# Zero bf16 matmuls in TensorE's waits of three stages of a fused Perceiver

### What does this kernel compute?

```python
x = x + L2_xattn(layernorm(x), ctx_512, Wq, Wkv_expand, Wout)     # x2: 16 heads of 16, causal softmax
x = x + L2_attn(layernorm(x), W_in, W_gate, b_gate, rms_w, W_out) # m2
x = x + L2_ffn(layernorm(x), gate_w, w13, w2, sw13, sw2)          # f2: top 6 of 16 experts and a shared one
# layernorm
m, v = mean(x), var(x); (x - m) / sqrt(v + 1e-5)
# m2, the body between its two products
xp = x @ W_in.T; i, f, o, c_t = split(xp @ W_gate.T + b_gate)
c = f * c + exp(i) * tanh(c_t)                                    # sigmoid on f and o, a scan over the sequence
h = o * tanh(c * rsqrt(mean(c * c) + 1e-6) * rms_w)
```

### What was edited?

A new helper issues n matmuls of a zero 128 x 128 weight with a zero 128 x 512 operand, both bf16, into a PSUM bank whose content nobody needs at that time. They are put in front of TensorE's waits: between the steps of the LayerNorm of x2, m2 and f2 (6, 6 and 8 of them), in x2 before the waits for the exponentials (4), for the copied probabilities (1) and for the scaled output (2), and in m2 before the waits for the inverse roots (3) and for the hidden state (2). The zeros are written once by VectorE at the start. The norm's one wait becomes five, each for a further step of the same norm.

```diff
+    def warm(self, pe, n, bank):
+        for _ in range(n):
+            pe.matmul(self.PS[:, bank, :], self.zeros[:, 0:P], self.zeros[:, :], start=True, stop=True)
...
+    g.zeros = g.sb("zeros", [P, 512], BF16)
...
 class LayerNorm:
     def tensor(self, pe):
-        pe.wait_ge(s["normed"], self.k + 1)
+        if self.counts:
+            g.warm(pe, self.counts[0], self.bank)
+            pe.wait_ge(s["aggr"], 3 * k + 1)
+            g.warm(pe, self.counts[1], self.bank)
+            pe.wait_ge(s["aggr"], 3 * k + 3)
+            g.warm(pe, self.counts[2], self.bank)
+            pe.wait_ge(s["rstd"], k + 1)
+            g.warm(pe, self.counts[3], self.bank)
+        pe.wait_ge(s["normed"], k + 1)
...
 class Attention:
+        self.idle = 4 if r == 2 else 0
+        self.ln = LayerNorm(g, counts=(1, 2, 2, 1) if r == 2 else None) ...
...
             g.fill_tensor(pe, self.group + ".scores")
+        g.warm(pe, self.idle, 0)
         pe.wait_ge(s["exped"], r + 1)
...
         g.carry(pe, self.total, self.kept, self.resid)
+        g.warm(pe, self.idle // 4, 0)
         pe.wait_ge(s["p_kept"], r + 1)
...
         mm.then_inc(s["weighed"], 1)
+        g.warm(pe, self.idle // 2, 0)
         pe.wait_ge(s["normed"], r + 1)
...
 class Experts:
+        self.s, self.ln = g.ex, LayerNorm(g, counts=(3, 2, 2, 1) if r else None)
...
 class NormedMemory:
+        self.g, self.ln = g, LayerNorm(g, counts=(1, 2, 2, 1))
...
         mm.then_inc(s["meaned"], 1)
+        g.warm(pe, 3, 1)
         pe.wait_ge(s["rooted"], 1)
...
         mm.then_inc(s["meaned"], 1)
+        g.warm(pe, 2, 1)
         g.carry(pe, self.total, self.kept)
```

More of the change, by code:

```diff
@@ L91, with __init__ @@
 class LayerNorm:
-    def __init__(self, g, src=None, keep=None, affine=None, turn=True):
+    def __init__(self, g, src=None, keep=None, affine=None, turn=True, bank=2, counts=None):
         self.g, self.k, self.affine, self.turn = g, g.norms, affine, turn
@@ L99, in __init__ @@
         self.xn = g.xn if keep is None else keep
+        self.bank, self.counts = bank, counts
         g.turns += turn
@@ L124, in tensor @@
     def tensor(self, pe):
-        g, s = self.g, self.s
-        pe.wait_ge(s["normed"], self.k + 1)
+        g, s, k = self.g, self.s, self.k
+        if self.counts:
[7 more added lines that the diff above has]
+        pe.wait_ge(s["normed"], k + 1)
         for c in range(2):
@@ L175, in __init__ @@
         self.kbank, self.vbanks = (5, (3, 4)) if self.own else (6, (7, 4)) if r == 0 else (6, (7, 6))
-        self.ln = LayerNorm(g) if not self.own or heads == 16 else None
+        self.ln = LayerNorm(g, counts=(1, 2, 2, 1) if r == 2 else None) if not self.own or heads == 16 else None
         g.adds += 1
@@ L1131, in __init__ @@
         self.chunks = [(c, min(P, width - c)) for c in range(0, width, P)]
-        self.s, self.ln = g.ex, LayerNorm(g)
+        self.s, self.ln = g.ex, LayerNorm(g, counts=(3, 2, 2, 1) if r else None)
         self.p = g.scratch(name + "_p", [P, E])
@@ L1305, in __init__ @@
     def __init__(self, g):
-        self.g, self.ln = g, LayerNorm(g)
+        self.g, self.ln = g, LayerNorm(g, counts=(1, 2, 2, 1))
         self.xp, self.IG, self.FG, self.OG, self.CG, self.CS = [
@@ L1648, in setup @@
     g.C, g.E, g.q3sum = g.sb("fold_C", [HQ, 2, 2, DC]), g.sb("fold_E", [P, 2, DC]), g.sb("q3_sums", [P, 6])
-    g.s = sems(nc, "g", "added ctx_copied")
+    g.s = sems(nc, "g", "added ctx_copied zeroed")
     g.total = g.X[:, :], None, False
@@ L1753, in _ @@
                     g.feed.place(group)
+                pe.wait_ge(g.s["zeroed"], 1)
                 g.feed.wait(pe, "start")
@@ L1792, in _ @@
             def _(v):
+                v.memset(g.zeros[:, :], 0.0).then_inc(g.s["zeroed"], 1)
                 g.feed.wait(v, "start")
```

### What does the profiler show before the change?

One profiled execution on the slowest core, in us unless ns is written; L12 is line 12 of the kernel. 1 busy time (PEld: TensorE's weight loads), 2 busy tenths in 40 slices (PEclk: granted clock), 3 DMA queues, 4 the chain that ended last, 5 costly groups with the idle time before them and its releaser, 6 DMA issues.

```text
span 414.0 us, 5055 instructions; the slowest of 8 cores (409.0 to 414.0 us)
## 1 busy us (share of the span) xinstructions
PE 342.6 (83%) x1877; PEld 248.8 (60%) x1878; DVE 158.5 (38%) x342; ACT 136.9 (33%) x368; POOL 40.9 (10%) x45
## 2 busy tenths in 40 slices
PE   2888599899898796579999887868999999976632
PEld 2566369688676424434665765845777897854411
DVE  3711832276343462441322213126751103434335
ACT  1126352313562542222541322322223326620221
POOL 1039940000000100000000000010000000001010
PEclk9998558899999689559999957676999659998956
DMA  7943278762000897005877967002889200000000
GB/s 158 233 132 80 77 220 208 257 173 69 0 2 0 271 235 258 2 0 209 268 243 236 284 142 256 0 2 68 256 265 272 87 2 0 2 0 0 2 0 13
DMA packets 27319, 51.54 MB, mean 124 GB/s; under 512 B 4734, under 2 KB 16736, under 8 KB 26784
## 3 DMA queue, kind: packets, MB, share of 16 engines
q1 hardware_dynamic: 27160, 51.21, 43.4%
q10 hardware_dynamic: 136, 0.02, 0.0%
HBM read 51.07 MB, written 0.13 MB: 124 GB/s over the span
## 4 chain that ended last, share of the span: by engine, by line
PE 72%; DVE 13%; ACT 8%; DMA 3%; issue 3%; POOL 1%; SPq 1%; POOLq 0%; DVEq 0%; ACTq 0%
PE PS L369 34%; PE PS L1169 6%; PE PS L805 3%; PE PS L701 3%; PE PS L708 2%; PE PS L698 2%; DMA s_sim<-s_sim 2%; PE PS L275 2%; PE PS L840 2%; PE PS L780 2%; PE PS L874 2%; ACT x_D L721 2%; PE PS L1162 2%; DVE at_Kbd L319 1%; PE PS L256 1%
## 5 line engine op out<-in xcount | busy, mean ns | idle before, releaser
L369 PE MATMUL PS<-ring_stream,xnT 128*128 128x352 f32 (+1 forms) x136 | 57.0, 566 | 0.0
L122 POOL TENSOR_TENSOR ln_rstd<-ln_var_eps,consts 128x1 f32<-128x1 f32 x13 | 7.2, 550 | 333.7 <-DVE ln_var_eps L112 333.7
L369 PEld LDWEIGHTS PS<-ring_stream,xnT 128*128 128x128 f32 x136 | 27.5, 207 | 20.7 <-issue 15.0
L721 ACT ACTIVATE x_D<-PS 64x128 f32<-64x128 f32 x64 | 17.3, 270 | 48.4 <-PE PS L708 28.5
L1169 PE MATMUL PS<-ring_stream,at_PT 128*128 128x256 f32 (+1 forms) x118 | 28.0, 379 | 0.0
L1286 DVE SCALAR_TENSOR_TENSOR f_h<-PS,f_p,f_sg 128x176 f32<-128x176 f32 (+1 forms) x24 | 11.7, 515 | 35.2 <-PE PS L369 35.1
L972 DVE TENSOR_REDUCE la_nmx<-PS 128x2 f32<-128x514 f32 x16 | 10.9, 683 | 35.9 <-PE PS L805 35.9
L1169 PEld LDWEIGHTS PS<-ring_stream,at_PT 128*128 128x128 f32 (+1 forms) x118 | 21.3, 190 | 2.3
L701 PE MATMUL PS<-ring_fold 64*96 64x64 f32 x128 | 21.1, 295 | 0.0
L1205 ACT ACTIVATE f_sg<-PS 128x352 f32<-128x352 f32 (+1 forms) x17 | 9.0, 527 | 35.1 <-PE PS L369 31.4
L701 PEld LDWEIGHTS PS<-ring_fold 64*96 64x96 f32 x128 | 16.2, 193 | 7.1 <-issue 7.1
(11 more groups left out here) (299 smaller groups left out, 620.0 us busy)
## 6 DMA issues: line engine op xcount, KB each, us to landing
ring_stream<-in_f1stream SPq DMA_DIRECT2D x24, 512.0 KB, 4.9
ring_stream<-in_f2stream SPq DMA_DIRECT2D x18, 352.0 KB, 5.0
ring_stream<-in_x1wide SPq DMA_DIRECT2D x8, 448.0 KB, 8.7
ring_stream<-in_f2stream SPq DMA_DIRECT2D x9, 384.0 KB, 4.9
ring_fold<-in_x1down SPq DMA_DIRECT2D x16, 160.0 KB, 3.5
ring_fold<-in_x3down SPq DMA_DIRECT2D x16, 160.0 KB, 5.2
ring_stream<-in_f0stream SPq DMA_DIRECT2D x4, 512.0 KB, 8.6
ring_wide<-in_x3wide SPq DMA_DIRECT2D x16, 128.0 KB, 4.1
```

The lines of the kernel that those rows point to most:

```text
L369: mm = pe.matmul(out, lhsT, rhs, start=(n == 0), stop=(n == len(pairs) - 1))
L721: a.activation(self.Dm[at:at + DC, new // 2, h * P:(h + 1) * P], ps[h * DC:(h + 1) * DC, self.AT_D:self.AT_D + P], ACT.Copy)
```

### How long did it take before?

| | |
|---|---|
| time, median of 3 runs | 420.13 us (415.83 to 430.04) |
| the profiled execution's own time | 416.06 us |
| span of the profile, slowest core | 414.0 us (cores 409.0 to 414.0) |
| mean granted TensorE clock, cores | 0.835 to 0.849 |
| TensorE busy | 342.6 us, 83% |
| VectorE, ScalarE, GpSimd busy | 158.5, 136.9, 40.9 us |
| chain that ended last | TensorE 72%, VectorE 13%, ScalarE 8% |

### Faster or slower?

The kernel now needs 2.7% less time.

The changed kernel takes 407.37 us (406.96 to 419.57, median of 4 runs), the kernel before, in 4 runs beside it, 424.68 us (415.83 to 430.04). The ratio is 0.9732, with a 95% interval of 0.9684 to 0.978: faster by 2.7%. Both kernels have runs in which some cores are disturbed and slower, and these are left out of every ratio here, so a ratio doesn't always match the medians.

What follows compares the result with a forecast made beforehand. TensorE was taken as the bound, much of it at 1.2 GHz. A 7 us gain less 2.2 us cost gave about 5 us off the undisturbed 416 us: 411 us likeliest, range 404 to 419 us.

Steps and rivals of the forecast that it cites:

- 7 us of gain: x2, m2's gates and f2's first products: 1, 2.5 and 3.5 us expected from work returning to full clock.
- 2.2 us of cost: Norms of x2 and m2: twelve zero products at 0.23 us, less 0.5 us, come on the chain.
- the likeliest case: Whole kernel: a time within 2% of the kernel before, chance 0.62; faster by over 2% had 0.30.
- Zeros in bf16 raise the clock: All filled waits, x2 to f2: zero products would raise TensorE's clock, the assumption behind the 7 us gain.
- the other side: All filled waits: zeros don't raise the clock, 32 products run twice as long, 6 us on the chain; 422 us.
- m2's gates and f2's first products give 2.5 and 3.5 us.: Dense work behind idle time that zeros fill: 2.5 of 3.1 us and 3.5 of 5.3 us gained.
- x2 gives 1 us of 6, as zeros will not hold the clock through the folding units.: x2's low stretch, mostly folding units: zeros before and behind won't hold the clock there, so 1 of 6 us.
- The six ahead of x2's transposes and the six of m2 cost 2.2 us on the chain, as a folding unit fills those waits.: Norms of x2 and m2: x2's gap is only 0.21 us, m2's alike, so twelve products add 2.2 us.
- the ceiling's 14.5: Three low-clock stretches, x2 to f2's first products: 28.9 us busy would save 14.5 us at full clock.

### Why was the prediction right in direction and range, and short in size?

The forecast was 411 us, range 404 to 419: 7 us of gain, out of the 14.5 us that the work done at half clock would save at full clock, less 2.2 us of cost. Measured are 407.37 us and a ratio of 0.9732 (0.9684 to 0.978); the likeliest case was given as within 2%, and the kernel is 2.7% faster. The slowest core's span went from 414.0 to 405.6 us, 8.4 us; the net gain had been put at 5. (The cost's own sum, 12 x 0.23 - 0.5, is 2.26.)

**The main cause** is that zero products with real work in them keep TensorE's clock at 2.4 GHz in waits that had let it fall to 1.2 GHz. In the kernel before, three stretches from x2 to f2's first products had a granted clock of 0.50 or 0.51, with 28.9 us of TensorE's work in them; in the changed kernel it is 1.00 from x2's start to f2's end on six of eight cores, and on the other two it fell for 10.2 and 3.4 us in all. With every zero product cut from 512 columns to 16, and as many instructions and waits, m2's 22.1 us and the experts' 39.8 us came back on six cores and the ratio was 1.0098 (1.0008 to 1.0188). The Trainium skill, page "TensorE: Matmul & The Clock Gate", Part 1, says that the throttled clock is the default and that activity releases it; by that rule the cut products should do next to nothing, and the trace agrees: in m2's gates the clock was 0.51 with 16 columns and 1.00 with 512.

**"Zeros in bf16 raise the clock" (the other side was that they don't, 422 us).** Right as far as the forecast needed it: with operands of nothing but zeros the clock is 1.00 through all three stretches on six of eight cores. Whether they also bring back one that has fallen wasn't told apart.

**"m2's gates and f2's first products give 2.5 and 3.5 us."** Right in mechanism. m2's 32 gate records take 3.84 instead of 6.21 us, the whole of m2 22.1 to 18.3 us. f2's first eight records take 2.61 instead of 5.04 us, the experts 39.8 to 37.9 and the norm with its transposes 3.3 to 3.0. Together 6.0 us at the median core, costs paid, where 6.0 had been put ahead of the costs.

**"x2 gives 1 us of 6, as zeros will not hold the clock through the folding units."** This is the step that failed. The reason given was that folding units had kept TensorE fully busy and the clock low, in x2 and from 325.2 us on. That they don't raise a clock that is low doesn't say that they lose one that is high. On core 1 of the changed kernel, the two folding units behind x2's scores ran from 240.75 to 244.4 us at 1.00, with six zero products before and four behind. x2's time went from 21.9 to 17.5 us between the two slowest cores: 4.5 us net, where the forecast had 1 gross. It is worth that much on cores whose clock fell for 13.7 us, two of eight before; on the other six it fell for 3.4 us only, and x2 went from some 18.1 to 17.7 us. The forecast read the slowest core alone. With the twelve products in x2's and m2's norms left out, four cores still held the clock through x2 and three fell for 13.7 us, so a few products decide on which side a core ends; in m2 seven of eight fell.

**"The six ahead of x2's transposes and the six of m2 cost 2.2 us on the chain, as a folding unit fills those waits."** Right in kind, twice too large. Six in a row take 1.30 us, 0.217 us each, from the start of the first to that of the transposes; the 0.23 estimated was good. The Trainium skill, page "TensorE: Matmul & The Clock Gate", Part 2, gives back-to-back products of 512 columns at the high clock about 216 ns each, and the trace agrees with 217. But without the twelve, x2 took 16.95 us against 17.45 (four cores) and m2 17.80 against 18.25 (one core), all at full clock: 1.0 us. The sum subtracted only TensorE's idle time ahead of the transposes. Without the six, ScalarE was still copying the folding unit's results when the transposes ended, and came to the norm's copy 0.34 us later in x2 and 0.33 in m2, so part of the delay would have been there in any case. And they aren't bought for nothing: with them left out, the kernel took 413.5 to 415.1 us in three of its four runs and the ratio was 0.9802 (0.9698 to 0.9906); that interval overlaps the changed kernel's, and the low stretches that came back are the firmer evidence.

**Left out: what happens behind f2.** Nothing is changed there, yet on six of eight cores of the changed kernel this part takes 86.0 instead of 90.1 us; on the slowest it takes 92.1, so that core gives 2 us back (two cores of the kernel before took 92.1 too). In both kernels the clock falls at some time behind f2, in the units that fold weights for the last cross-attention (x3): before, 3.2 to 3.4 us behind, for 17.1 us; with the change, 9.7 to 9.9 us behind, for 6.8 us, on those six cores. With seven more zero products in f2's norm, which put f2 1.1 us later, the clock fell 5.0 to 8.8 us behind it, for 10.2 to 13.7 us, and the part took a median of 89.5 us. And on two cores of the run with 16-column products, where f2 ended 34.7 instead of 34.3 us after the clock rose, it took 86.0 us too. With the twelve products of x2's and m2's norms left out, it took 90.0 us on three cores where f2 ended 51.4 us after the rise, and 86.0 on two where it ended 51.9 us after. So shifts of half a microsecond to one, against the clock's own changes, move 2 to 4 us here. It wasn't part of the sum, and it isn't a gain to count on: f2's end came to a lucky offset on six cores and not on the other two, the slowest one among them.

The slowest core's account: x2 -4.48, m2 -3.80, norm -0.26, experts -2.09, behind f2 +2.00, ahead of x2 +0.20, which makes the 8.4 us. Up to f2's end that is 10.6 us of the ceiling's 14.5, costs paid. The medians of the eight cores went by -0.5, -3.9, -0.3, -1.9 and -4.1 in x2, m2, norm, experts and behind f2.

Open: how f2's 1.9 us divides between m2's last fillers and those of f2's norm, as neither was left out alone; and what x2's fillers alone are worth in time, as without them the ratio was 0.9694 (0.9571 to 0.9817), an interval that holds the changed kernel's.

### What carries over to other kernels?

Where a profile shows TensorE busy at half clock behind waits of a microsecond or two, take half of that work's time as the ceiling (10.6 of 14.5 us came on the slowest core here), look at every core and not at the slowest alone, and fill the waits with wide products: those of 512 columns held the clock on six of eight cores, those of 16 columns did nothing. Put them where a wait is really empty: the eight in f2's norm fitted a gap of 2.14 us and cost nothing, the twelve behind folding units cost 1.0 us and were needed all the same, and more than an empty norm holds is time lost (seven more cost 1.1 us, and the part behind them took 3.5 us more at the median). Then read the stages behind the change: a stage in which the clock changes may gain or lose microseconds by its offset alone.

### What did the runs show of the hardware?

- Work that doesn't bring a low clock back may hold a high one for a while: TensorE was busy at 0.50 with folding units for 3.40 of 3.40 us in the kernel before, and at 1.00 for 9.40 of 9.80 us behind f2 on core 3 of the changed kernel, with the same kind of units.
- A low stretch is long or short by small things. x2 in the kernel before fell for 13.7 us on cores 0 and 1 and for 3.4 us on the other six, with the same instructions.
- A time that the clock's changes govern can move by microseconds with nothing changed in it: the part behind f2 took 86.0 us on the cores where f2 ended 51.9 us after the clock rose, and 90.0 us where it ended 51.4 us after.
- bf16 products of zeros, 512 columns wide, held the clock at 1.00 from x2 to f2's end on six of eight cores; with 16 columns and the same 128 x 128 weight loads the clock was 0.50 or 0.51 again in m2's gates and from m2's end into f2. The Trainium skill, page "TensorE: Matmul & The Clock Gate", Part 1, says that a throttle on peak current depends on the data and isn't tripped by zeros; the clock in these traces has only its two levels, 0.50 and 1.00, so no run here shows such a throttle.
